# Relative positions normalised and projected inside the first stage of a two-layer vision tower

## The diff under test

The body of `position_phase` becomes a class `Position` whose parts are called from the streams of `s4_phase`; the phase is deleted. The operations and their order on each engine are the same as before. The new buffers `rel`, `gain`, `off`, `wp` and `cols` belong to the first stage; `reT`, `pos`, `re` and the statistics lie in `tmp`, and the PSUM tiles are `pt[0]`, `pt[1]` and `pt[2]` of the stage.

- SyncE: the five loads behind the stage's three, then the wait for `pos_ready`, the store and its wait.
- VectorE: `normalise`, all of it with the copy of the transposes and the adding of the columns, between the operands of the second half and the class token, and so ahead of the copy of group 8.
- ScalarE: `root` ahead of the copy of group 9.
- TensorE: `transposes` behind the pair of groups 8 and 9, `products` behind the pair 10 and 11, and one more wait ahead of the stage's last transposes.

```diff
+class Position:
+    def __init__(self, nc, ph, ident, a, pt, pp, room):
+        self.nc, self.ident, self.a, self.pt, self.pp = nc, ident, a, pt, pp
+        self.reT = room[:, 0:2]
+        self.pos = room[:, 2:6].rearrange("p (m c) n -> p m c n", m=2)
+        self.re = room[:, 6:8].rearrange("p a b -> p (a b)")
...
+        self.st, self.t = room[:, 8, 0:6], room[:, 9, 0:6]
...
+    def loads(self, sp):
+        a = self.a
+        for dst, src in ((self.rel, a.A["rel"]), (self.gain, a.A["ln_g"].to_broadcast([P, D])),
+                         (self.off, a.A["ln_b"].to_broadcast([P, D])), (self.w, a.A["wp"]), (self.cols, a.A["bp"])):
+            sp.dma_start(dst[:], src).then_inc(self.c_in, 16)
+
+    def store(self, sp):
+        sp.wait_ge(self.pos_ready, 2)
+        sp.dma_start(self.a.pos, self.pos).then_inc(self.stored, 16)
+        sp.wait_ge(self.stored, 16)
+
+    def normalise(self, dve, own):
...
+        dve.wait_ge(self.c_in, 16 * 5)
+        own(V.bn_stats(st, rel))
...
+        V.tensor_tensor(var, v, qd, ALU.add).then_inc(self.var_ready, 1)
+        dve.wait_ge(self.std_ready, 1)
...
+        V.tensor_tensor(re, re, self.off[:], ALU.add).then_inc(self.re_ready, 1)
+        dve.wait_ge(self.t_ps, 1)
+        V.tensor_copy(self.reT, self.pt[:, 0, 0:D].rearrange("p (c n) -> p c n", c=KC)).then_inc(self.t_ready, 1)
+        for m in range(2):
+            dve.wait_ge(self.p_ps, m + 1)
+            for f in range(KC):
+                last = V.tensor_scalar(self.pos[:, m, f], self.pp[m][:, 0, f * P:(f + 1) * P], self.cols[:, m, f:f + 1], None, ALU.add)
+            last.then_inc(self.pos_ready, 1)
+
+    def root(self, act):
+        act.wait_ge(self.var_ready, 1)
+        self.nc.scalar.activation(self.t[:, 5:6], self.t[:, 4:5], ACT.Sqrt).then_inc(self.std_ready, 1)
+
+    def transposes(self, pe):
+        pe.wait_ge(self.re_ready, 1)
+        for c in range(KC):
+            last = self.nc.tensor.transpose(self.pt[:, 0, c * P:(c + 1) * P], self.re[:, c * P:(c + 1) * P], self.ident[:])
+        last.then_inc(self.t_ps, 1)
+
+    def products(self, pe):
+        pe.wait_ge(self.c_in, 16 * 5)
+        pe.wait_ge(self.t_ready, 1)
+        for m in range(2):
+            for f in range(KC):
+                for c in range(KC):
+                    last = self.nc.tensor.matmul(self.pp[m][:, 0, f * P:(f + 1) * P], self.w[:, m, c, f * P:(f + 1) * P],
+                                                 self.reT[:, c], start=c == 0, stop=c == KC - 1)
+            last.then_inc(self.p_ps, 1)

-def s4_phase(nc, h, ident, A):
+def s4_phase(nc, h, ident, A, attn1):
...
+        position = Position(nc, ph, ident, attn1, pt[0], pt[1:3], tmp)
...
             sp.dma_start(cls[:], A["cls"]).then_inc(cl, 16)
+            position.loads(sp)
+            position.store(sp)
...
             for g in [*range(first), *range(first + 1, len(groups), 2)]:
+                if g == first + 1:
+                    position.root(act)
                 act.wait_ge(kdone, g + 1)
...
             for z in range(Z):
                 operands(z)
 
+            position.normalise(dve, own)
             dve.wait_ge(cl, 16)
...
                                 last.then_inc(kdone, 1)
+                if g == first:
+                    position.transposes(pe)
+                if g == first + 2:
+                    position.products(pe)
             pe.wait_ge(*copied(len(groups) - 2))
             pe.wait_ge(*copied(len(groups) - 1))
             pe.wait_ge(edge, 1)
+            pe.wait_ge(position.pos_ready, 2)
...
-def position_phase(nc, ident, a):
...
-            s4_phase(nc, h, ident, A)
+            s4_phase(nc, h, ident, A, a)
...
-            position_phase(nc, ident, a)
```

More of the change, by code:

```diff
@@ L130, in _ @@
             pool.wait_ge(done, 1)
-def s4_phase(nc, h, ident, A):
+class Position:
[4 more added lines that the diff above has]
+        self.re = room[:, 6:8].rearrange("p a b -> p (a b)")
+        self.rel = ph.sb("rel", [P, D])
+        self.gain, self.off = ph.sb("gain", [P, D]), ph.sb("off", [P, D])
+        self.w, self.cols = ph.sb("wp", [P, 2, KC, D]), ph.sb("cols", [P, 2, KC])
+        self.st, self.t = room[:, 8, 0:6], room[:, 9, 0:6]
+        self.c_in, self.var_ready, self.std_ready, self.re_ready, self.t_ps, self.t_ready, self.p_ps, self.pos_ready, self.stored = (
+            ph.sem(f"pos_{n}") for n in ("c_in", "var", "std", "re", "t_ps", "t_ready", "p_ps", "ready", "stored"))
+    def loads(self, sp):
[8 more added lines that the diff above has]
+    def normalise(self, dve, own):
+        V, st, re, rel = self.nc.vector, self.st, self.re, self.rel[:]
+        s, d, v, qd, var, rstd = (self.t[:, n:n + 1] for n in range(6))
+        dve.wait_ge(self.c_in, 16 * 5)
+        own(V.bn_stats(st, rel))
+        V.tensor_tensor(s, st[:, 1:2], st[:, 4:5], ALU.add)
+        V.tensor_tensor(d, st[:, 1:2], st[:, 4:5], ALU.subtract)
+        own(V.tensor_tensor(v, st[:, 2:3], st[:, 5:6], ALU.add))
+        V.tensor_scalar(s, s, 0.5, None, ALU.mult)
+        V.tensor_scalar(v, v, 1.0 / D, EPS, ALU.mult, ALU.add)
+        own(V.scalar_tensor_tensor(qd, d, 0.25, d, ALU.mult, ALU.mult))
+        V.tensor_tensor(var, v, qd, ALU.add).then_inc(self.var_ready, 1)
+        dve.wait_ge(self.std_ready, 1)
+        own(V.reciprocal(rstd, rstd))
+        own(V.tensor_scalar(re, rel, s, rstd, ALU.subtract, ALU.mult))
+        own(V.tensor_tensor(re, re, self.gain[:], ALU.mult))
+        V.tensor_tensor(re, re, self.off[:], ALU.add).then_inc(self.re_ready, 1)
[23 more added lines that the diff above has]
+            last.then_inc(self.p_ps, 1)
@@ L1438, in __init__ @@
         self.h = dram("h", (B, SP, D))
-def position_phase(nc, ident, a):
[L1444 to L1505, removed]
-                for f in range(KC):
-                    for c in range(KC):
-                        last = nc.tensor.matmul(pp[m][:, 0, f * P:(f + 1) * P], w[:, m, c, f * P:(f + 1) * P], reT[:, c],
-                                                start=c == 0, stop=c == KC - 1)
-                last.then_inc(p_ps, 1)
```

## What the kernel has to compute

```python
h = s4_kernel(...)                       # (8, 256, 256): from state parameters and x
h = concat([cls_token, h], axis=1)       # (8, 257, 256)
h = h + attention0(layernorm(h))         # causal, one head
h = h + moe0(layernorm(h))               # 15 experts, top 3, and a shared one
h = h + attention1(layernorm(h))         # 16 heads, relative positions
h = h + moe1(h)                          # 32 experts, top 4
```

```python
re = (rel_emb - mean(rel_emb)) / sqrt(var(rel_emb) + 1e-05) * ln_g + ln_b    # (128, 256)
pos_k = re @ Wpk + bpk
pos_q = re @ Wpq + bpq
```

## Where the time went without the edit

| | us |
|---|---|
| median of 3 runs | 2028.17 |
| lowest and highest of the runs | 2021.44, 2034.0 |
| the profiled execution's own time | 2023.88 |
| its span, first to last instruction | 2022.1 |
| TensorE matmul busy | 1411.1 |
| VectorE busy | 1053.9 |
| ScalarE busy | 629.3 |
| GpSimd busy | 694.4 |

### Its profile

How to read it: one execution, slowest core, us unless ns; L and a number is a source line. 1 busy time by engine, 2 the same in 40 slices (tenths; PEclk the granted TensorE clock), 3 DMA queues, 4 the chain that set the end, 5 groups by cost and what they waited for, 6 DMA issues and landing times. The chain is left out here.

```text
span 2022.1 us, 37307 instructions
## 1 busy us (share of the span) xinstructions
PE 1411.1 (70%) x13394; PEld 1166.5 (58%) x13394; DVE 1053.9 (52%) x3354; ACT 629.3 (31%) x1582; POOL 694.4 (34%) x621
## 2 busy tenths in 40 slices
PE   0537987965789882770876546999843578888884
PEld 0536765745578772550765424777643477777772
DVE  8973444346233331630369954777436845555554
ACT  0001331113134331110477633666321233332221
POOL 6430000006177765300620010201110557777761
PEclk9999997985599996875998867999855689999996
DMA  0000001020299994422126685545003079999995
GB/s 27 1 1 17 1 0 48 21 105 0 81 298 306 297 277 115 110 88 87 43 101 256 255 291 178 168 150 174 1 11 137 0 232 298 304 283 295 288 281 145
DMA packets 144407, 291.80 MB, mean 144 GB/s; under 512 B 28088, under 2 KB 113796, under 8 KB 141716
## 3 DMA queue, kind: packets, MB, share of 16 engines
q1 hardware_dynamic: 104852, 243.75, 34.5%
q0 software_dynamic: 39424, 46.31, 11.3%
HBM read 209.85 MB, written 80.05 MB: 143 GB/s over the span
## 5 line engine op out<-in xcount | busy, mean ns | idle before, releaser
L1190 POOL DMA_INDIRECT moe_sum<-ex_y,moe_idcols x160 | 254.7, 1592 | 125.6 <-ACT ex_y L1270 70.3
L1219 PE MATMUL ex_pg<-ex_xT,ex_w 128*128 128x128 f32 x1280 | 181.7, 286 | 36.0 <-DMA ex_w<-in_m_w 25.0
L1182 POOL DMA_INDIRECT ex_xg<-moe_rows,moe_idcols x160 | 160.5, 1003 | 104.6 <-issue 73.7
L1219 PEld LDWEIGHTS ex_pg<-ex_xT,ex_w 128*128 128x128 f32 x1280 | 158.2, 194 | 57.3 <-issue 28.3
L1748 PE MATMUL bi_ps<-bi_pos,bi_spread 64*32 64x128 f32 x4128 | 139.6, 291 | 66.9 <-ACT bi_spread L1758 49.6
L1219 PE MATMUL ex_pl<-ex_xT,ex_w 128*128 128x128 f32 x1280 | 171.9, 278 | 0.0
L1270 ACT ACTIVATE ex_y<-ex_py,moe_wcols 128x256 f32<-128x256 f32 x160 | 75.8, 474 | 303.2 <-DMA moe_sum<-ex_y,moe_idcols 247.2
L1748 PEld LDWEIGHTS bi_ps<-bi_pos,bi_spread 64*32 64x32 f32 x4128 | 120.0, 115 | 86.5 <-ACT bi_spread L1758 59.7
L1228 PE MATMUL ex_py<-ex_w,ex_mid 128*128 128x256 f32 x640 | 165.2, 381 | 1.0 <-DVE ex_mid L1317 0.6
L1219 PEld LDWEIGHTS ex_pl<-ex_xT,ex_w 128*128 128x128 f32 x1280 | 158.8, 195 | 0.0
L2177 ACT ACTIVATE a_pr<-a_sc,a_nm 128x257 f32<-128x257 f32 x256 | 115.6, 500 | 100.5 <-DVE a_nm L2133 100.4
(11 more groups left out here) (353 smaller groups left out, 2794.8 us busy)
## 6 DMA issues: line engine op xcount, KB each, us to landing
ex_w<-in_m_w SPq DMA_DIRECT2D x160, 771.0 KB, 6.2
a_bt<-attn_bias SPq DMA_DIRECT2D x64, 516.0 KB, 5.8
attn_bias<-bi_T SPq DMA_DIRECT2D x14, 2322.0 KB, 8.4
moe_sum<-rt_zero SPq DMA_DIRECT2D x4, 2304.0 KB, 9.5
pj_yg<-moe_sum POOLq DMA_DIRECT2D x16, 258.0 KB
out_yg<-moe_sum SPq DMA_DIRECT2D x16, 256.0 KB, 3.7
ex_xg<-moe_rows,moe_idcols POOLq DMA_INDIRECT x160
moe_sum<-ex_y,moe_idcols POOLq DMA_INDIRECT x160, 6.0
```

Source lines behind the costliest of these rows:

```text
L1182: nc.gpsimd.indirect_dma_start(xg[t % R][:], None, m.table, bass.IndirectOffsetOnAxis(idcols[:, t:t + 1], 0)).then_inc(x_in[t % R], 16)
L1190: nc.gpsimd.indirect_dma_start(m.sums[t % 2], bass.IndirectOffsetOnAxis(idcols[:, t:t + 1], 0), y[t % R][:], None, compute_op=ALU.add).the ...
L1219: last = nc.tensor.matmul(banks[q][:, 0, f * P:(f + 1) * P], up(r, c, f0 + f), xT[q][:, c], start=c == 0, stop=c == KC - 1)
```

## Timing with the edit

The edit saved 0.7% of the run time.

The changed kernel took 2012.73 us, the median of 5 runs (2007.27 to 2017.93), against 2026.83 us for 5 runs of the kernel before (2017.08 to 2034.0). The ratio is 0.993 with a 95% interval of 0.9905 to 0.9956, so 14 us less by the medians and between 9 and 19 by the interval: faster, and within 1%. The forecast was 2016.4 us, or 11.8 less. Of the 22 runs of the kernel before that stand beside the first four experiments, two were slow (2177.91 and 3506.59 us) and are left out of the ratios; the median of the other 20 is 2029.4 us.

The account below looks back on a forecast made before the run. Phases between barriers each cost their longest chain; TensorE sets the first stage's time from 136.62 us. Removing 18.0 and adding 6.2 gives -11.8 us, from 2028.17 to 2016.4 us; own range 2010 to 2022, whole range 2007 to 2024.

Parts of the forecast that it names:

- The removed phase: Position phase ahead of the bias phase: deleting it with its barrier takes away 18.0 us, all on the path.
- the bias phase keeps its own 6.5 us: Bias phase start: from SP's first issue to VectorE's first work stays 6.5 us after the deletion.
- Case C: Bias phase: the gap between phases was partly needed, so its start grows; at most 3 to 6 us, 2021; chance 0.09.
- The addition: First stage: the moved work adds 6.2 us, bounds 3.9 to 7.2.
- three of its terms: First stage, on TensorE: transposes 0.45 us, products with the wait behind them 5.48 us, restart 0.25 us.
- restart of 0.25 us: TensorE, first stage: the first pair after a wait takes 8.44 us, later ones 8.19, so restarting costs 0.25 us.
- The loads, the normalising, the root at nothing: First stage: the five loads cost 0 with 40 us of cover, normalising 0 with 5 us; table load near 107 us.
- case D: First stage: normalising is late, so TensorE also waits after pair 8/9; some 2019 us; chance 0.02.
- The wait behind the products: First stage: TensorE idles about 1.7 us ahead of pair 12/13, waiting for VectorE's copy of group 8.
- The level of the clock: First stage: TensorE runs at the lower level, 1.2 GHz, so position-phase prices carry over; 16 products about 3.8 us.
- Case A: First stage: the products raise TensorE's clock and the work behind shrinks by 10.7 us, to 2006; chance 0.10.
- Case B: First stage: at the fast level, falls in the idle time behind the products; work behind slows, say 2038; chance 0.03.

Follow-up runs that it names:

- the first four experiments: Changed kernel with the positions' work left out (2006.33 us), the old phase kept as well (2033.26), group 8 copied first (2014.08), the five loads issued later (2010.0).
- gain and offset late: Kernel with the positions' work in the engines' idle times, but ScalarE applies gain and offset while copying the transposes out, instead of VectorE; 2010.24 us, ratio 0.9914.
- the second comparison: The changed kernel run again unedited, against the kernel before: 2010.0 us against 2024.5, ratio 0.9917.

## Review

### Why the prediction was right

**The removed phase (18.0 us).** Shown. It was 17.97 in the profile and 18.14 when kept; leaving all the work out took 16 to 30 us off. Its claim that the bias phase keeps its own 6.5 us held (6.2 here, 6.5 with the work left out). Case C, with TensorE idle for some 39 us before the bias phase, cost nothing: neither the start of that phase nor its length grew (227.09 us for 227.15).

**The addition (6.2 us).** The profile has 6.41, of which 0.75 is the scatter at the start; the stage's own part is 5.7 here, and by the ends of the stage it is 6.1 in the two undisturbed profiles and 5.8 in the second one of the changed kernel, which starts 0.11 us earlier, so 5.95. What is missing to 6.1 in those two is what their products were faster (3.30 and 3.58 us for 3.78). The sum was good to half a microsecond, and part of that was luck: three of its terms were off and made up for each other. Counted on TensorE with 8.19 us for each pair: the transposes cost 146.35 - 137.40 - 8.19 = 0.76 us, not 0.45. The products with the wait cost 159.11 - 145.62 - 8.19 = 5.30 us in the kernel with late loads, not 5.48. Counted from the first product itself it is 159.11 - 153.95 = 5.16 us: the column sums end at 158.38, as forecast, but the copy of group 8 starts at 158.41, beside the class token (158.29) and the edge (158.44), so their 0.27 us don't come on top. And the "restart of 0.25 us" doesn't exist: the 0.25 between 8.44 and 8.19 is the latency from the last pass to VectorE's copy, which is there in each pair and was already in the first one; from TensorE's restart to the last copy it is 16.63 us, which is 8.44 + 8.19.

**The loads, the normalising, the root at nothing.** Right. The covers were there as stated: normalising done at 140.5 for 145.7, the table load at 107.99, so case D didn't come up.

**The wait behind the products.** Right in place and owner, 1.39 us for a forecast of 1.7. Changing VectorE's order removed it.

**The level of the clock.** The conclusion was right and one of its reasons wrong. In the changed kernel the first products' weight loads (154.6 to 155.6 us) took 324 ns and the last (157.4 to 158.1) 209:

```profile
L200 PEld LDWEIGHTS s_pt<-s_tmp,s_wp 128*128 128x128 f32 x5 | 1.1, 324 | 0.1
...
L200 PEld LDWEIGHTS s_pt<-s_tmp,s_wp 128*128 128x128 f32 x4 | 0.6, 209 | 0.0
```

so the products do start at the lower level, 1.2 GHz, as in the old phase (330 ns a load at PEclk 0.50), and its prices carried over. PEclk for the same stretches:

```profile
154.00:156.00 2.00, 2.00 (x18) 1.94 (x17) 0.00 (x0) 0.62 (x1) 0.00 (x0) 1.00 0.00 0
160.00:161.00 1.00, 1.00 (x20) 1.00 (x18) 0.00 (x0) 0.00 (x0) 0.00 (x0) 0.87 0.18 68
```

It says 1.00 for 154 to 156 too, where the loads contradict it; by 161 to 162 it has fallen to 0.50. As the prediction said, this column isn't to be trusted so early. But the reason given for the narrow stream, "222 ns is more than 128 columns at the fast level", proved nothing. With the products four times the narrow loads took 222 ns at the upper level as well.

**Case A, the products raise the clock.** Its first half happened: in this profile the 16 products took 3.30 us instead of 3.78, and in others 3.56 and 3.58, while in two they took the full 3.78. Its price of 10.7 us was wrong for the two pairs: the narrow stream's 64 ns a pass don't change with the level. What the stage's last transposes would do at the upper level wasn't seen, as the level had fallen by then.

**Case B, the level falls and the stage slows.** The idle time came and the pairs behind it took the same 16.6 us. By the run with the products four times there was nothing to lose in the pairs.

The whole time moved by 14 us by the medians, with 11.8 inside the interval of 9 to 19; in the second comparison 11.8 lies at the very edge of the interval of 12 to 22. That the whole time follows the steps of the first stage to a microsecond is not shown, and a finer statement than the steps of the timeline give is not to be had from the runs.

### What to carry to other kernels

A small phase between two barriers costs its whole chain, here 18 us for 4 us of TensorE work, and its price can be read as the distance between the first issues of it and the next phase. Moving such weights-only work into a stage where one engine sets the time costs what it takes from that engine, plus what is queued behind the waits of its helpers: put the copies on which that engine depends ahead of a helper's wait for the moved work, or put the work where the bounding engine itself waits. Where a whole time scatters by more than the step in question, compare the same points of several timelines, and look at a shifted start in more than one profile before it is given a cause.

### What the runs showed of the hardware that was not expected

- A stream of narrow passes (64 by 64 weights, 32 columns, two row halves in turn) runs at 64 ns a pass at either level of TensorE's clock: two pairs took 16.60 us in the changed kernel, mostly at 0.50, and the same in the kernel with the products four times, where their first 4.6 us (162.81 to 167.4) were at 1.00. What bounds it wasn't looked for.
- 33 us of that stream don't raise the level: in the kernel with gain and offset late PEclk had fallen to 0.50 by 114 us and stayed there through the whole second stream (the row below). Under the stream a raised level falls (at 167.4 in the kernel with the products four times). The 16 passes of 128 by 128 by 128 raised it before they were through in three of the five profiles that have them behind pair 10/11 (3.30, 3.56 and 3.58 us; 3.78 in the other two).

```profile
137.00:170.00 33.00, 32.92 (x512) 32.86 (x512) 2.30 (x5) 1.93 (x3) 0.00 (x0) 0.50 0.01 2
```

- An operation of VectorE on one column per partition can take 2.26 us instead of 0.16: it ends with the GpSimd operation that runs beside it.
